# VectorE's setup of a fused two-layer vision transformer taken apart: block 0's patch normalisation first, most constants after it

**Profile.** How to read it: one execution, slowest core, us unless ns; L and a number is a source line. 1 busy time by engine, 2 the same in 40 slices (tenths; PEclk the granted TensorE clock), 3 DMA queues, 4 the chain that set the end, 5 groups by cost and what they waited for, 6 DMA issues and landing times. The chain is left out here.

```text
span 1611.9 us, 28292 instructions
## 1 busy us (share of the span) xinstructions
PE 1417.4 (88%) x10823; PEld 1003.4 (62%) x10823; DVE 753.6 (47%) x2030; ACT 590.0 (37%) x1269; POOL 438.7 (27%) x314
## 2 busy tenths in 40 slices
PE   2677898999899899989998998999597568999996
PEld 2545666767676776667676766766465445666664
DVE  4253364675567456555736664673443431222221
ACT  1231533462354246334614533462232212333332
POOL 0061241042214113320602332041101023455553
PEclk9788898999899999989999998999688678999999
DMA  7300000000001000000000010000009022333332
GB/s 263 122 5 18 1 23 1 9 8 23 2 9 30 1 9 8 23 2 9 9 23 9 2 30 1 9 8 1 8 25 371 8 73 35 53 54 51 53 52 35
DMA packets 30467, 59.57 MB, mean 37 GB/s; under 512 B 12890, under 2 KB 24298, under 8 KB 26959
## 3 DMA queue, kind: packets, MB, share of 16 engines
q1 hardware_dynamic: 17209, 44.01, 8.2%
q0 software_dynamic: 11328, 13.42, 5.0%
q10 hardware_dynamic: 1798, 0.32, 0.1%
HBM read 46.22 MB, written 12.11 MB: 36 GB/s over the span
## 5 line engine op out<-in xcount | busy, mean ns | idle before, releaser
L604 ACT ACTIVATE we<-bank 128x288 f32<-128x288 f32 (+3 forms) x400 | 182.4, 499 | 257.0 <-PE bank L822 93.9
L753 PE MATMUL bank<-xTB,we 128*128 128x288 f32 x704 | 215.1, 443 | 28.2 <-DVE big L1229 24.3
L580 POOL TENSOR_TENSOR var<-var,const 100x36 f32<-100x36 f32 x32 | 199.8, 6245 | 58.7 <-DVE we L1184 58.1
L753 PEld LDWEIGHTS bank<-xTB,we 128*128 128x128 f32 x704 | 135.2, 205 | 78.0 <-DVE big L1229 25.4
L1520 PE MATMUL bank<-we,xgT 128*128 x408 | 150.0, 491 | 0.0
L822 PE MATMUL bank<-we 128*128 128x288 f32 x512 | 136.8, 420 | 1.6 <-ACT we L604 1.6
L836 PE MATMUL bank<-we 128*101 128x512 f32 x256 | 124.2, 614 | 1.9 <-ACT we L604 1.7
L753 PE MATMUL bank<-big,we 128*128 128x288 f32 x512 | 125.5, 406 | 0.0
L1479 POOL DMA_INDIRECT out<-yx,slot x51 | 80.9, 1587 | 131.6 <-ACT yx L1601 108.2
L753 PE MATMUL bank<-we 128*128 128x288 f32 x448 | 114.7, 415 | 0.6 <-ACT we L604 0.6
L822 PEld LDWEIGHTS bank<-we 128*128 128x128 f32 x512 | 97.5, 196 | 27.8 <-ACT we L604 2.2
(11 more groups left out here) (170 smaller groups left out, 2239.2 us busy)
## 6 DMA issues: line engine op xcount, KB each, us to landing
we<-in_we SPq DMA_DIRECT2D x1, 11968.0 KB
we<-in_patches SPq DMA_DIRECT2D x8, 864.0 KB, 5.6
we<-in_we SPq DMA_DIRECT2D x1, 3264.0 KB
we<-in_w_qkv SPq DMA_DIRECT2D x1, 3072.0 KB
token_x<-xg SPq DMA_DIRECT2D x8, 288.0 KB, 2.6
out<-big SPq DMA_DIRECT2D x8, 288.0 KB, 2.6
we<-in_we SPq DMA_DIRECT2D x1, 2176.0 KB
we<-in_w_tree SPq DMA_DIRECT2D x1, 2048.0 KB, 15.7
```

Source lines behind the costliest of these rows:

```text
L580: nc.gpsimd.tensor_tensor(var[:, 2, :], var[:, 1, :], minus[0:SP2, 0:L], ALU.pow).then_inc(mix_rstd.sem, 1)
L604: nc.scalar.activation(dst, src, ACT.Identity, **kw).then_inc(sem.sem, 1)
L753: last = nc.tensor.matmul(dst, weight[0:n, k, cols], x[0:n, k, :], start=k == 0, stop=k == chunks - 1)
```

**Old kernel.**

| what | before |
|---|---|
| median of 3 runs | 1613.42 us (1611.09 to 1614.23) |
| the profiled execution's own time, its span | 1613.75 us, 1611.9 us |
| busy over the span: PE, PEld, DVE, ACT, POOL | 88%, 62%, 47%, 37%, 27% |
| issue of the reads of patches, w_tok, const on SyncE's queue | 0.94, 1.39, 1.86 us |
| VectorE's fills of load, sc, prob, xTA: starts | 0.81, 1.07, 1.78, 2.54 us |
| the eight fills of banks: first start, last start, one | 3.63, 8.29, 0.48 us |
| VectorE's split of b_e (L1040, L1042) | 8.81 to 12.25 us |
| issue of bias_parts, of w_qkv | 12.28, 13.78 us |
| VectorE's small constants (L1051 to L1062) | 16.61 to 19.24 us |
| GpSimd's inverse root (L555, L558): starts, last one's duration | 22.89, 23.17, 0.89 us |
| VectorE's first work on the embedding (L1069) starts, idle before | 39.82 us, 13.80 us (for PE L760) |
| first product with w_qkv (L822) starts | 51.79 us |

**Task.**

```python
def tok(img, ln1_w, W, ln2_w):
    x = patchify(img)                      # 64 x 36 x 768
    x = layernorm(x) * ln1_w
    x = einsum('bnd,ed->bne', x, W)        # 768 -> 256
    return layernorm(x) * ln2_w + posemb
h = tok(x, ...)
h = h + reattention(_layernorm(h), w_qkv, reattn_w, ...)   # softmax, mix over heads, norm over heads
h = h + trees(_layernorm(h), W_in, b_in, W_out)            # 8 trees, one path of depth 7 in each
h = h + attention(_layernorm(h), w_in, b_in, w_out, b_out)
h = h + experts(_layernorm(h), gate, w1, b1, w3, b3, w2, b2, shared...)   # top 2 of 16
```

**Patch.** In VectorE's program the setup is taken apart. The eight fills of banks come first. The statistics of block 0's patches follow as soon as the patches are in; then the scaling of `w_tok` and the fill of `load` (`scale`), then the normalisation of the patches, then the split of the experts' biases and the small constants (`setup`). GpSimd takes the fills of `xTA` and `prob`; the fill of `sc` is gone (it is written by copies of banks over all its partitions). `const` is read ahead of `w_tok`, and `g_ln1` first on ScalarE's queue with a semaphore of its own. SyncE issues `bias_parts` after the big weights, and no longer waits for the split before `w_qkv`. TensorE waits for the banks before its first transposes, for `scale` before its first product with `w_tok`, and for `setup` and GpSimd's fills before `xA`; ScalarE waits for `setup` at `xA`.

```diff
--- before.py
+++ after.py
@@ -67,8 +67,11 @@
 MIDDLE = 14
 REGION = T + 128
 SLOT_ROWS = (E_ - 1) * REGION + (TILES + 1) * 128
-SPLIT = 12 + 5
-SETUP = 28 + 5
+BANKS = 8
+SCALED = BANKS + 7
+SPLIT = SCALED + 5
+SETUP = SPLIT + 10
+CLEARED = 2
 LOOKED_UP = 2 * NT + 7
 RT_STEPS = LOOKED_UP + 7
 PLACED = 10
@@ -339,6 +342,8 @@
         b_in = semaphore("b_in")
         parts_out = semaphore("parts_out")
         small_in = semaphore("small_in")
+        gain_in = semaphore("gain_in")
+        cleared = semaphore("cleared")
         qkv_in = semaphore("qkv_in")
         rest_in = semaphore("rest_in")
         pe_passed = semaphore("pe_passed")
@@ -436,9 +441,9 @@
         ranked = sig("ranked", 8 + NT)
         emptied = semaphore("emptied")
 
-        first = [(w_tok[:, :, :], dram["w_tok"]), (const[:, :], dram["const"])]
+        first = [(const[:, :], dram["const"]), (w_tok[:, :, :], dram["w_tok"])]
         small = [
-            (g_ln1[:, :], dram["g_ln1"]), (wx[:, :], dram["wx"]), (toward32, dram["toward"]),
+            (wx[:, :], dram["wx"]), (toward32, dram["toward"]),
             (b_tree[:, :], dram["b_tree"]), (b_sh1[:, :], dram["b_sh1"]), (b_in1[:, :], dram["b_in1"]),
             (g_ln2[:, :], dram["g_ln2"].partition_broadcast(TT)), (g_head[:, :], dram["g_head"]),
             (b_out0[:, :], dram["b_out0"]), (b_out1[:, :], dram["b_out1"]),
@@ -522,13 +527,13 @@
                         for dst, src in first:
                             sp.dma_start(dst, src).then_inc(first_in, 16)
 
-                        sp.wait_ge(made, SPLIT)
-                        sp.dma_start(bias_parts, parts.rearrange("e k n -> e (k n)")).then_inc(parts_out, 16)
                         sp.wait_ge(small_in, 16 * len(small))
                         sp.dma_start(w_qkv[:, :, :], dram["w_qkv"]).then_inc(qkv_in, 16)
                         sp.dma_start(att[:, :, :, :].rearrange("q g m i -> q (g m i)"), dram["att_sums"]).then_inc(qkv_in, 16)
                         for dst, src in rest:
                             sp.dma_start(dst, src).then_inc(rest_in, 16)
+                        sp.wait_ge(made, SPLIT)
+                        sp.dma_start(bias_parts, parts.rearrange("e k n -> e (k n)")).then_inc(parts_out, 16)
                         sp.dma_start(slots, dram["empty"]).then_inc(emptied, 16)
                         sp.dma_start(token_x[T:T + 128, :], dram["zeros"]).then_inc(emptied, 16)
                         sp.dma_start(out_dram[T:T + 128, :], dram["zeros"]).then_inc(emptied, 16)
@@ -557,6 +562,8 @@
                 n = mid.shape[-1]
                 nc.gpsimd.tensor_tensor(out, mid, minus[0:mid.shape[0], 0:n], ALU.pow).then_inc(done.sem, 1)
 
+            nc.gpsimd.memset(xTA[:, :, :], 0.0).then_inc(cleared, 1)
+            nc.gpsimd.memset(prob[:, :, :], 0.0).then_inc(cleared, 1)
             pool.wait_ge(first_in, 16 * len(first))
 
             def steps(s, r):
@@ -603,10 +610,10 @@
             def copy(dst, src, sem, **kw):
                 nc.scalar.activation(dst, src, ACT.Identity, **kw).then_inc(sem.sem, 1)
 
+            act.dma_start(g_ln1[:, :], dram["g_ln1"]).then_inc(gain_in, 16)
             act.dma_start(b32, dram["b_e"]).then_inc(b_in, 16)
             for dst, src in small:
                 act.dma_start(dst, src).then_inc(small_in, 16)
-            act.wait_ge(made, SETUP)
 
             def turn_in(xT, turned, ready, r, k, base=0):
                 act.wait_ge(turned.sem, turned.at(r, k + 1))
@@ -630,6 +637,8 @@
                     act.wait_ge(emb.sem, emb.at(r, m + 1))
                     copy(yTA[:, m, :], bank[m][:, 0:TB], emb_T)
                 if s == "xA":
+                    if r == 0:
+                        act.wait_ge(made, SETUP)
                     act.wait_ge(xA_turned.sem, xA_turned.at(r, 1))
                     for m in range(DC):
                         copy(images[:, m, :, 0:L], bank[m][:, 0:TB].rearrange("p (n l) -> p n l", n=IB), xTA_ready)
@@ -769,7 +778,6 @@
                 last.then_inc(turned.sem, 1)
 
             pe.wait_ge(first_in, 16 * len(first))
-            pe.wait_ge(made, SETUP)
 
             def outB(r, g):
                 pe.wait_ge(projB_T.sem, projB_T.at(r, 2 * g + 2))
@@ -791,6 +799,8 @@
             def steps(s, r):
                 if s[:5] == "turnp":
                     if s == "turnp0":
+                        if r == 0:
+                            pe.wait_ge(made, BANKS)
                         for j in range(NT):
                             pe.wait_ge(patch_norm.sem, patch_norm.at(r, j + 1))
                     for k in range(2 * int(s[5:]), 2 * int(s[5:]) + 2):
@@ -803,11 +813,16 @@
                 if s[:5] == "embed":
                     m = int(s[5:])
                     freed(hM_ready, r - 1, NT)
+                    if r == 0:
+                        pe.wait_ge(made, SCALED)
                     project(bank[m][:, 0:TB], w_tok, wide, slice(m * 128, (m + 1) * 128), KP, emb, ready=(patch_T, r))
                 if s == "turne":
                     pe.wait_ge(emb_T.sem, emb_T.at(r, 2))
                     turn_out(yTA, 0, emb_turned)
                 if s == "xA":
+                    if r == 0:
+                        pe.wait_ge(made, SETUP)
+                        pe.wait_ge(cleared, CLEARED)
                     pe.wait_ge(xA_ready.sem, xA_ready.at(r, NT))
                     turn_back(xA, 0, xA_turned)
                 if s[:2] == "qk":
@@ -1029,39 +1044,41 @@
                 ins.then_inc(made, 1)
                 dve.wait_ge(made, n[0])
 
-            step(v.memset(load[:, :], 0.0))
-            step(v.memset(sc[:, :, :], 0.0))
-            step(v.memset(prob[:, :, :], 0.0))
-            step(v.memset(xTA[:, :, :], 0.0))
             for i in range(8):
                 step(v.memset(bank[i][:, :], 0.0))
-            dve.wait_ge(b_in, 16)
-            for k in range(3):
-                step(v.tensor_copy(parts[:, k, :], b32))
-                if k < 2:
-                    step(v.tensor_tensor(b32, b32, parts[:, k, :], ALU.subtract))
-            assert n[0] == SPLIT
-            dve.wait_ge(parts_out, 16)
-            dve.wait_ge(small_in, 16 * len(small))
-            dve.wait_ge(first_in, 16 * len(first))
-
-            for k in range(KP):
-                step(v.tensor_scalar(w_tok[:, k, :], w_tok[:, k, :], g_ln1[:, k:k + 1], None, ALU.mult))
-
-            step(v.tensor_reduce(wm[:, 0:1], wx[:, :], X, ALU.add, negate=True))
-            step(v.tensor_scalar(wm[:, 1:2], wm[:, 0:1], 1.0 / H, None, ALU.mult))
-            step(v.tensor_scalar(wx[:, :], wx[:, :], wm[:, 1:2], None, ALU.add))
-            step(v.tensor_tensor(mix8[:, :, :], wx[:, :].unsqueeze(1).to_broadcast([128, IG, H]),
-                                 C("query").unsqueeze(2).to_broadcast([128, IG, H]), ALU.mult))
-            step(v.tensor_scalar(b_tree2[:, :], b_tree[:, :], 0.5, None, ALU.mult))
-            step(v.tensor_scalar(b_sh12[:, :], b_sh1[:, :], 0.5, None, ALU.mult))
-            for c in range(DC):
-                step(v.tensor_scalar(b_k1[:, c, :], C("head4"), b_in1[:, 2 + c:3 + c], None, ALU.mult))
-            step(v.tensor_scalar(b_q1[:, :], b_in1[:, 0:2], 0.25, None, ALU.mult))
-            step(v.tensor_copy(toward[:, :], toward32))
-            v.tensor_copy(token[:, :, :], C("token", TT).rearrange("p (e j) -> p e j", e=2)).then_inc(made, 1)
-            dve.wait_ge(made, SETUP + 1)
-            assert n[0] == SETUP, n[0]
+
+            def scale():
+
+                dve.wait_ge(gain_in, 16)
+                dve.wait_ge(first_in, 16 * len(first))
+                for k in range(KP):
+                    step(v.tensor_scalar(w_tok[:, k, :], w_tok[:, k, :], g_ln1[:, k:k + 1], None, ALU.mult))
+                step(v.memset(load[:, :], 0.0))
+                assert n[0] == SCALED
+
+            def setup():
+
+                dve.wait_ge(b_in, 16)
+                for k in range(3):
+                    step(v.tensor_copy(parts[:, k, :], b32))
+                    if k < 2:
+                        step(v.tensor_tensor(b32, b32, parts[:, k, :], ALU.subtract))
+                assert n[0] == SPLIT
+                dve.wait_ge(small_in, 16 * len(small))
+                step(v.tensor_reduce(wm[:, 0:1], wx[:, :], X, ALU.add, negate=True))
+                step(v.tensor_scalar(wm[:, 1:2], wm[:, 0:1], 1.0 / H, None, ALU.mult))
+                step(v.tensor_scalar(wx[:, :], wx[:, :], wm[:, 1:2], None, ALU.add))
+                step(v.tensor_tensor(mix8[:, :, :], wx[:, :].unsqueeze(1).to_broadcast([128, IG, H]),
+                                     C("query").unsqueeze(2).to_broadcast([128, IG, H]), ALU.mult))
+                step(v.tensor_scalar(b_tree2[:, :], b_tree[:, :], 0.5, None, ALU.mult))
+                step(v.tensor_scalar(b_sh12[:, :], b_sh1[:, :], 0.5, None, ALU.mult))
+                for c in range(DC):
+                    step(v.tensor_scalar(b_k1[:, c, :], C("head4"), b_in1[:, 2 + c:3 + c], None, ALU.mult))
```

(11 more changed lines are left out.)

**After the run.** The edit hardly moved the run time (-0.15%).

| | before | after |
|---|---|---|
| median of 20 runs each | 1613.32 us | 1610.62 us (1608.4 to 1613.02) |
| ratio | | 0.9985, 95% interval 0.9978 to 0.9992 |
| span of the profiled execution | 1611.9 us | 1608.8 us |

The change gains 2.7 us, a quarter of what was forecast, and the range of the forecast, 1600.0 to 1607.5 us, does not hold the time.

The account below looks back on a forecast made before the run. The prediction took VectorE's setup list to bound the start and TensorE the rest: starting TensorE 10.7 us earlier gives 1613.4 - 10.7 = 1602.7 us. It predicted 1602.8 us, range 1600.0 to 1607.5, with 0.94 for faster.

Parts of the forecast that it names:

- the start was bound by VectorE's list: Setup: TensorE stands still until 26.17 us because VectorE works through fills, bias split, store wait, scaling and constants before block 0's statistics.
- the sum up to TensorE's start: Setup: fills, patches at 6.9 us, statistics to 10.4, scaling to 13.5, normalisation 1.85; TensorE starts at 15.4 to 15.5 us.
- the read of the weights imposes nothing: First query and key product: weights issued at about 13.8 us as before, first use moves from 51.8 to 41 us.
- nothing later has a fixed time of its own: After TensorE's start: TensorE, 88% busy, sets the pace, so the 10.7 us gain arrives whole at the end.
- TensorE's clock as the strongest danger: 120 to 300 us: low clock stretch lasting 100 us longer adds about 13 us, giving 1616 us; slower overall had chance 0.02.
- the gain is kept to the end: From TensorE's earlier start to the kernel's end: the whole 10.7 us should arrive, giving 1602.7 us.
- The forecast sum, 10.7 us: Setup: how much earlier TensorE starts, from 26.17 us to about 15.4 to 15.5 us.

**Why the prediction was wrong.**

**Main cause.** The changed kernel took 1610.62 us, 2.7 us less than before, and not some 11 less, because TensorE's first product with the query and key weights waits for two reads, and the second, a table of ones and zeros with 101 rows (`att_sums`), lands at 51 us whatever VectorE does. Before, the product started at 51.79 us, 1.7 us after that table's last packet had ended (50.08 us); the wait was covered, with hardly any slack. In the changed kernel 0.69 us passed from the last packet (50.39 us) to the product, so before an estimated 1.0 us was to spare; the product moved by that, less the 0.3 us by which the packets came later, 0.7 us. After, TensorE stood idle for 12.81 us in front of it. With a semaphore of its own for the table the changed kernel took 1599.56 us; with the table's rows read as 96 and 5 it took 1599.06 us. The same semaphore in the kernel before changed nothing (1612.14 us). Both halves are needed: the earlier start alone gives 2.7 us (from 1613.32), the table taken out of the wait alone nothing, both together 12.6 to 13.3 us (1612.14 - 1599.56 and, against the kernel before beside those runs, 1612.35 - 1599.06).

**That the start was bound by VectorE's list, and the sum up to TensorE's start: right.** Forecast were statistics from 6.9 us and TensorE's start at 15.4 to 15.5 us. Measured were 7.42 and 15.66 us, 10.5 us earlier than the 26.17 of before and not 10.7. The patches landed 0.4 us later than before the change (6.4 us after their issue and not 6.0), `w_tok`, now last, was in at about 11.1 us, and the biases' split and the small constants (15.44 to 21.54 us) were off the path, with 5.91 us of idling behind them. What the sum left out lies on ScalarE, behind TensorE's start, and is told at the end of this section.

**That the read of the weights imposes nothing: the step that failed.** The prediction said that the query and key weights are issued at about 13.8 us as before, that their first use moves from 51.8 to 41 us, and that nothing later has a fixed time of its own. It gave the read an issue and no landing, and looked at one read where the wait counts two. The weights were issued at 14.43 us, and their packets had ended by about 25 us, which would have been early enough; the table's ended at 50.39 us. The product moved by 0.71 us and not by 10.7. Signs stood in the profile before. From 22 to 27 us the queue moved only 24 to 31 GB/s, beside some 400, and the DMA engines were 93% busy from 39 to 52 us. In the list of issues both reads of the wait stand without a time of landing:

```profile
we<-in_w_qkv SPq DMA_DIRECT2D x1, 3072.0 KB
...
we<-in_att_sums SPq DMA_DIRECT2D x1, 454.5 KB
```

A missing landing is a question, not a zero; here the packets answer it.

**Why the table is slow: that its 101 rows go one after the other is shown.** Its 101 packets of 4608 bytes ran one behind the other, never more than 2 in flight, for 26.5 us. Split into 96 rows and 5 the same packets took 2.9 us with up to 18 in flight, as many as the 128 rows of the query and key weights had. With all later reads held back it still took 18.0 us, 4608 bytes in 178 ns or 26 GB/s, while the whole queue moved 24 to 32 GB/s. The Trainium skill, "DMA: Bandwidth & Descriptors", section "Why a DMA increments its semaphore by 16 and not by 1", says that a transfer from SyncE's queue runs on the largest number of engines up to 16 that divides the slowest dimension of both its sides, and gives 127 partitions as a case of 1. By that rule 101 rows, a prime as well, get one engine and 96 get all 16, and both measurements agree.

**Where the 2.7 us came from.** 0.71 us is the earlier product. By the first scores, the products of queries and keys (L851, L866 after), the lead was 71.10 - 69.35 = 1.75 us, for the products between ran in 17.7 us and not 18.7: TensorE's granted clock was 0.50 from 52 to 56 us before and 0.63 after, and 0.78 and 1.00 in the next 4 us (0.50 is the lower of its two levels, 1.2 GHz, and 1.00 the upper, 2.4 GHz). Ahead of that TensorE had idled from 39.8 to 49.8 us before, and after from 27.4 to 51.1 us but for 1.2 us of transposes. The windows of the kernel before, then of the changed one (granted clock third from the end):

```profile
52.00:56.00 4.00, 4.00 (x9) 2.85 (x10) 0.52 (x1) 0.41 (x1) 0.00 (x0) 0.50 0.54 167
56.00:60.00 4.00, 4.00 (x14) 2.96 (x14) 0.00 (x0) 1.36 (x4) 0.00 (x0) 0.78 0.07 31
```

```profile
52.00:56.00 4.00, 4.00 (x12) 2.83 (x12) 0.00 (x0) 0.82 (x2) 0.00 (x0) 0.63 0.45 125
56.00:60.00 4.00, 4.00 (x18) 3.16 (x17) 0.00 (x0) 1.64 (x4) 0.00 (x0) 1.00 0.25 86
```

That is one profiled execution of each kernel, and so is the rest of the lead, by the stores of each block: 0.3 us at 303 us, 2.0 us at 740 us, 3.2 us at 1286 us. So the 1.75 us did not simply stay, and where the 2.7 us of the end arise beyond the first 0.71 was not settled.

**TensorE's clock as the strongest danger: it did not come true.** From 120 to 200 us it was granted 0.83 before and 0.81 after, and 0.95 in both from 200 to 300 us. When the whole gain was let through, by the table's own semaphore, the clock was 0.83 and 0.95 in the same stretches, and the gain arrived at the end. So the part of the forecast that the gain is kept to the end once it has passed the first product was right; 12.6 us at the end came with 11.5 us at the product (51.79 to 40.27 us); the difference of 1.1 us is within what single executions scatter.

**A gain that was not forecast.** ScalarE's load of its activation table takes 1.28 us. Before, ScalarE waited for the setup ahead of its first work, and the load came only after TensorE's first transposes, ahead of their copy; after, with that wait moved to `xA`, the load ran from 12.44 us, in idle time. The kernel before, then the changed one:

```profile
26.97 1.28 ACT L604 ACT_TABLE_LOAD   x1 [26.97 <-PE bank L800]
28.26 0.71 ACT L604 ACTIVATE we<-bank 128x288 f32<-128x288 f32 x2
```

```profile
16.41 0.89 ACT L611 ACTIVATE we<-bank 128x288 f32<-128x288 f32 x2 [2.69 <-PE bank L810]
```

From TensorE's first transpose to the first copy it took 28.26 - 26.17 = 2.09 us before and 16.41 - 15.66 = 0.75 us after, 1.3 us less. The load stood at 26.98 us in the kernel before with the table's own semaphore and at 12.27 to 12.53 us in every kernel with the new setup. No run moved ScalarE's wait alone, so that this wait is what held the load is argued and not shown. The forecast sum, 10.7 us, had no such term; once the table is out of the way it is part of the 12.6 us.

**What to carry to other kernels.**

When a change moves the start of a chain, follow it to every place where it meets something that does not move with it, and read there when that thing lands, not when it was issued. If the list shows no landing, the DMA rate over time still shows a read that crawls: here 24 to 31 GB/s beside some 400. One semaphore for several reads makes the first user wait for the slowest, so give a read that is needed later its own. Choose the number of rows of a transfer so that its packets run side by side; splitting 101 rows into 96 and 5 took a read from 26.5 to 2.9 us.

**What the runs showed of the hardware that was not expected.**

One transfer whose packets go one by one holds up those behind it. In the kernel before SyncE's issue of `w_out`, the next read behind the table, took 12.03 us. In the changed kernel SyncE's issue of `w_tree`, two reads behind the table, took 13.86 us, and from 27 to 30 us the queue moved 24 to 27 GB/s although some 7 MB of weights were still to be read; with the table split the same issue took 0.53 us, the rate stayed above 250 GB/s until 47 us, and the last packet of the queue ended 24 us earlier (48.2 us and not 72.4). Why the issue itself stands still was not tested.

The table's packets were slowed by their neighbours: 178 ns a packet alone, 262 ns on average beside the other weights. In the changed kernel a packet took 180 ns in the mean from 28 to 30 us, while nothing else moved, and 301 to 345 ns in the mean of each 2 us from 32 to 50 us, and there was no gap between one packet and the next in either stretch. Whether the packets share one engine's time with those of the other weights or the path to memory was not separated.
